# The last stage of a layer on eight cores, rewritten with features on partitions

## The diff under test

The last stage keeps features on partitions throughout. For each of 32 chunks of 128 features, two matmuls make the attention output of all 1024 tokens, and one VectorE operation adds bias and residual (read from the transposed input `xT_til`) and writes x2 as bf16. Each chunk is used as it is made: six matmuls with 512 columns add it to the mean (a matmul with 1/4096 in every place), to the LoRA ranks and to the first block of 128 output features. ScalarE squares it and VectorE adds the squares up. x2 is not normalised: the FFN runs on x2 itself, and its eviction adds the mean times the negative sum of each weight row and multiplies by the reciprocal deviation. Those row sums come from 32 matmuls with one column for each of the 32 output blocks, and for LoRA. The residual of the output is made again (attention output by two matmuls, x read a second time), so x2 does not go to DRAM. Weights have four buffers of one output block each. Several loads (output weights, LoRA, first weights, 13 chunks of x) are issued during the last head, into places that it does not use. The output is stored transposed, by ScalarE's queue. The parts of the diff below are cut to its core; the lines taken out are those of the last stage above.

```diff
--- before.py
+++ after.py
...
+
+        C = Carver(0, 16384)
         c_la = C.take(32 * 128, BF16).rearrange("p (c f) -> p c f", c=32)
+        c_x2b_hi = [C.take(TOK, BF16) for _ in range(16)]
+        c_ring = [C.take(TOK, F32) for _ in range(6)]
+        C = Carver(AB, AB + 4096)
+        c_wf = [C.take(32 * 128, BF16).rearrange("p (c f) -> p c f", c=32) for _ in range(2)]
+        C = Carver(a_x0, a_x0 + 3072 + 2304)
+        c_xE = [C.take(TOK, F32) for _ in range(3)]
+        c_woT = C.take(D, BF16)
+        C = Carver(a_x0 + 8192, a_x0 + 8192 + 4096)
+        c_xV = [C.take(TOK, F32) for _ in range(4)]
+        C = Carver(a_x0 + 8192, a_x0 + 8192 + 4096)
+        c_wf += [C.take(32 * 128, BF16).rearrange("p (c f) -> p c f", c=32) for _ in range(2)]
+
+        C = Carver(16384, AB)
         c_lb = C.take(D, BF16)
+        C = Carver(AB + 4096, a_x0)
+        c_x2b = [C.take(TOK, BF16) for _ in range(8)]
+        C = Carver(a_x0 + 3072 + 2304, a_x0 + 8192)
+        c_m = C.take(TOK, F32)
+        c_rs = C.take(TOK, F32)
+        C = Carver(a_x0 + 8192 + 4096, OS_BASE)
+        c_x2b += [C.take(TOK, BF16) for _ in range(8)]
+        c_x2b += c_x2b_hi
+        c_sq = [C.take(TOK, F32) for _ in range(2)]
+        c_acc = C.take(TOK, F32)
+        c_t1 = [C.take(512, F32) for _ in range(2)]
+        c_t2 = [C.take(512, F32) for _ in range(2)]
         c_hT = C.take(TOK, BF16)
...
+
+        c_outs = c_sq[0][:, 0:512], c_sq[0][:, 512:1024], c_sq[1][:, 0:512], c_sq[1][:, 512:1024]
+
+
+        def c_xT(i):
+            return c_xV[i] if i < 4 else c_xE[i - 4] if i < 7 else c_ring[(i - 7) % 6]
...
+            def load_xT(i):
+
+                slot = i if i < 7 else 7 + (i - 7) % 6
+                y.dma_start(out=c_xT(i).rearrange("p (a b) -> p a b", a=2),
+                            in_=bass.AP(d_xT, (i % 32) * 512, [[32 * 512, 128], [128 * 32 * 512, 2], [1, 512]])
+                            ).then_inc(s_xT[slot], 16)
+
+
+            y.wait_ge(pv_mm, NST * (NH - 1))
+            y.wait_ge(q_mm, 6 * NPAIR)
+            y.wait_ge(up_mm, 32 * NH)
+            for i in range(13):
+                load_xT(i)
+            for i in range(13, 64):
+                if i - 6 < 32:
+                    y.wait_ge(x2_ev, i - 6 + 1)
+                else:
+                    y.wait_ge(fr_ev, 2 * (i - 6 - 32 + 1))
+                load_xT(i)
+            for i in range(4):
...
+            def load_wf(o):
+                g.dma_start(out=c_wf[o % 4].rearrange("p c f -> p (c f)"),
+                            in_=bass.AP(d_wfT, o * (128 * 32 * 128), [[32 * 128, 128], [1, 32 * 128]])).then_inc(s_wf[o % 4], 16)
+
+
+            g.wait_ge(q_mm, 6 * NPAIR)
+            g.wait_ge(up_mm, 32 * NH)
+            g.wait_ge(sc_mm, 2 * NST * (NH - 1))
+            g.dma_start(out=c_woT, in_=d_woT.ap()).then_inc(s_wo, 16)
+            g.dma_start(out=c_la.rearrange("p c f -> p (c f)"), in_=d_laT.ap()).then_inc(s_la, 16)
+            load_wf(0)
+            load_wf(1)
+
+            g.wait_ge(sc_mm, 2 * NST * NH)
             g.dma_start(out=c_lb, in_=d_lbT.ap()).then_inc(s_lb, 16)
+            g.wait_ge(x2_ev, 4)
+            load_wf(2)
+            load_wf(3)
+            for o in range(4, 32):
+                g.wait_ge(nw_mm, o - 2)
+                load_wf(o)
...
+            for dc in range(32):
+                s.wait_ge(x2_ev, dc + 1)
+                if dc >= 2:
+                    s.wait_ge(sq2_add, max(dc - 2, 1))
+                s.activation(c_sq[dc % 2], c_x2b[dc], AF.Square).then_inc(sq2_rdy, 1)
+            s.wait_ge(mean_mm, 1)
+            s.copy(c_m, ps[:, 0:1024]).then_inc(m2_cp, 1)
+            s.wait_ge(var2, 1)
+            s.activation(c_rs, c_rs, AF.Sqrt).then_inc(std2, 1)
+            for i in range(64):
+                s.wait_ge(fo, i + 1)
+                s.dma_start(out=d_out[(i // 2) * 128:(i // 2) * 128 + 128, (i % 2) * 512:(i % 2) * 512 + 512],
+                            in_=c_outs[i % 4]).then_inc(s_out[i % 4], 16)
...
+            v.memset(sb_invd_bf[:, :], 1.0 / D).then_inc(a_set, 1)
+            v.tensor_tensor(sb_bres[:, :], sb_bo[:, :], sb_fb[:, :], ALU.add).then_inc(bres, 1)
...
+            def add_squares2(dc):
+                v.wait_ge(sq2_rdy, dc + 1)
+                if dc == 1:
+                    v.tensor_tensor(c_acc, c_sq[0], c_sq[1], ALU.add).then_inc(sq2_add, 1)
+                else:
+                    v.wait_ge(sq2_add, dc - 1)
+                    v.tensor_tensor(c_acc, c_acc, c_sq[dc % 2], ALU.add).then_inc(sq2_add, 1)
+
+            for dc in range(32):
+                v.wait_ge(op_mm, dc + 1)
+                v.wait_ge(s_xT[dc if dc < 7 else 7 + (dc - 7) % 6], 16 if dc < 7 else 16 * ((dc - 7) // 6 + 1))
+                v.scalar_tensor_tensor(c_x2b[dc], ps[:, 3072:4096], sb_bo[:, dc:dc + 1], c_xT(dc),
+                                       op0=ALU.add, op1=ALU.add).then_inc(x2_ev, 1)
+                if dc >= 2:
+                    add_squares2(dc - 1)
+            add_squares2(31)
+            v.wait_ge(m2_cp, 1)
+            v.scalar_tensor_tensor(c_rs, c_m, -1.0, c_m, op0=ALU.mult, op1=ALU.mult).then_inc(nmm2, 1)
+            v.wait_ge(nmm2, 1)
+            v.wait_ge(eq2_mm, 1)
+            v.scalar_tensor_tensor(c_rs, ps[:, 3072:4096], EPS, c_rs, op0=ALU.add, op1=ALU.add).then_inc(var2, 1)
+
+            def copy_sums(n):
+                v.wait_ge(nw_mm, n + 1)
+                v.tensor_copy(sb_nwf[:, n:n + 1], bank(7)[:, n:n + 1]).then_inc(nw_ev, 1)
+
+            v.wait_ge(std2, 1)
+            v.reciprocal(c_rs, c_rs).then_inc(rs2, 1)
+            copy_sums(0)
+            v.wait_ge(la_mm, 1)
+            v.wait_ge(nw_ev, 1)
+            v.scalar_tensor_tensor(c_acc, c_m, sb_nwf[:, 0:1], ps[:, 1024:2048], op0=ALU.mult, op1=ALU.add).then_inc(ht_a, 1)
+            v.wait_ge(ht_a, 1)
+            v.wait_ge(v_coef, 1)
+            v.tensor_scalar(c_hT, c_acc, scalar1=sb_coef[:, :], scalar2=None, op0=ALU.mult).then_inc(ht_ev, 1)
+            for o in range(32):
+                copy_sums(o + 1)
+                for j in range(2):
+                    n = 2 * o + j
+                    half = slice(j * 512, j * 512 + 512)
+                    if n >= 2:
+                        v.wait_ge(fo, n - 1)
+
+                    v.wait_ge(fr_mm, n + 1)
+                    v.wait_ge(bres, 1)
+                    v.wait_ge(s_xT[7 + (25 + o) % 6], 16 * ((25 + o) // 6 + 1))
+                    v.scalar_tensor_tensor(c_t2[j], bank(6), sb_bres[:, o:o + 1], c_xT(32 + o)[:, half],
+                                           op0=ALU.add, op1=ALU.add).then_inc(fr_ev, 1)
+
+                    v.wait_ge(ff_mm, n + 1)
+                    v.wait_ge(nw_ev, o + 2)
+                    v.scalar_tensor_tensor(c_t1[j], c_m[:, half], sb_nwf[:, o + 1:o + 2], bank((2 * o + 4) % 6 + j),
+                                           op0=ALU.mult, op1=ALU.add).then_inc(ff_a, 1)
+                    v.wait_ge(ff_a, n + 1)
+                    v.wait_ge(rs2, 1)
+                    v.tensor_tensor(c_t1[j], c_t1[j], c_rs[:, half], ALU.mult).then_inc(ff_b, 1)
+                    v.wait_ge(ff_b, n + 1)
+                    v.wait_ge(fr_ev, n + 1)
+                    if n >= 4:
+                        v.wait_ge(s_out[n % 4], 16 * (n // 4))
+                    v.tensor_tensor(c_outs[n % 4], c_t1[j], c_t2[j], ALU.add).then_inc(fo, 1)
...
+            def attention_out(dc):
+                if dc > 0:
+                    t.wait_ge(x2_ev, dc)
+                for j in range(2):
+                    mm = t.matmul(bank(6 + j), c_woT[:, dc * 128:dc * 128 + 128], b_osbf[:, j * 512:j * 512 + 512],
                                   start=True, stop=True)
                 mm.then_inc(op_mm, 1)
+
+            def use_x2(dc):
+
+                t.wait_ge(x2_ev, dc + 1)
+                for b, w, done in ((0, sb_invd_bf[:, :], mean_mm), (2, c_la[:, dc, :], la_mm), (4, c_wf[0][:, dc, :], None)):
+                    for j in range(2):
+                        mm = t.matmul(bank(b + j), w, c_x2b[dc][:, j * 512:j * 512 + 512], start=(dc == 0),
+                                      stop=(dc == 31 and b < 4))
+                    if dc == 31 and b < 4:
+                        mm.then_inc(done, 1)
+
+            t.wait_ge(s_wo, 16)
+            attention_out(0)
             t.wait_ge(s_la, 16)
+            t.wait_ge(s_wf[0], 16)
+            for dc in range(1, 32):
+                attention_out(dc)
+                use_x2(dc - 1)
+            use_x2(31)
+            t.wait_ge(sq2_add, 31)
+            for j in range(2):
+                mm = t.matmul(bank(6 + j), sb_invd[:, :], c_acc[:, j * 512:j * 512 + 512], start=True, stop=True)
+            mm.then_inc(eq2_mm, 1)
+
+            def row_sums(n):
+
+                if n == 0:
+                    t.wait_ge(var2, 1)
+                else:
+                    t.wait_ge(nw_ev, n)
                 for dc in range(32):
```

(239 more changed lines are left out.)

54 lines of the change are left out of this document (1 added, 53 removed).

## The program it belongs to

```python
o = jnp.einsum('bhqk,bhkv->bhqv', attn, v)
out = jnp.einsum('bhsv,Hv->bsH', o, Wo) + bo      # Wo: 4096 x 128
x = x + out                                        # called x2 below
y = (x - mean(x)) / sqrt(var(x) + 1e-5)            # over 4096 features
h = jnp.einsum('bsd,nrd->nbsr', y, lora_A)         # 8 x 16 ranks
lora_out = jnp.einsum('nbsr,nor->bso', h, lora_B * coef)
x = x + (y @ W.T + bias) + lora_out                # W: 4096 x 4096
```

## Baseline

| | |
|---|---|
| time, median of 3 executions | 5758.84 us (lowest 5758.02) |
| profiled execution: its own time | 5779.96 us |
| profiled execution: span of the slowest core | 5778.4 us |
| spans of the 8 cores | 5735.4 to 5778.4 us |
| mean granted TensorE clock of that core | 0.938 |
| TensorE busy, whole span | 90% |
| VectorE, ScalarE busy | 61%, 57% |
| chain of waits: TensorE, VectorE, issue, ScalarE, DMA | 77, 10, 5, 4, 3% |

### One profiled run, no edit

The page is one execution under the profiler, slowest core; times in us unless marked ns, Lnnn a source line. Parts: engine busy times, 40 slices in busy tenths (PEclk is TensorE's granted clock), DMA queues, the critical chain, the costliest instruction groups (busy, mean ns, idle before and its releaser), DMA issues.

```text
span 5778.4 us, 89103 instructions; the slowest of 8 cores (5735.4 to 5778.4 us)
## 1 busy us (share of the span) xinstructions
PE 5175.9 (90%) x30536; PEld 2252.8 (39%) x30536; DVE 3550.4 (61%) x4279; ACT 3279.1 (57%) x3923; POOL 109.8 (2%) x233
## 2 busy tenths in 40 slices
PE   6988888999999999999999999999999994366788
PEld 2433333444444444444444444444444431132333
DVE  4266766577776777777777777777776764431111
ACT  3045554667767677677677776767767773310000
POOL 0000000000000000000000000000000000000000
PEclk9999888899999999999999999999999996568999
DMA  8365553110110101101001011010010003445443
GB/s 136 62 107 96 89 93 67 23 37 6 32 35 5 35 15 23 35 5 35 15 23 35 5 35 31 7 37 15 23 35 5 14 1 93 118 88 95 109 110 109
DMA packets 72810, 279.56 MB, mean 48 GB/s; under 512 B 7347, under 2 KB 27956, under 8 KB 54580
## 3 DMA queue, kind: packets, MB, share of 16 engines
q0 software_dynamic: 29888, 148.39, 16.1%
q1 hardware_dynamic: 42486, 125.49, 6.5%
HBM read 380.80 MB, written 36.70 MB: 72 GB/s over the span
## 4 chain that ended last, share of the span: by engine, by line
PE 77%; DVE 10%; issue 5%; ACT 4%; DMA 3%; DVEq 0%; ACTq 0%; another core or an unknown queue 0%; POOL 0%; POOLq 0%
PE ps L1089 16%; PE ps L1075 16%; PE ps L1078 9%; PE ps L1175 8%; PE ps L1049 7%; PE ps L1043 7%; DVE arena L701 5%; PE ps L1025 5%; PE ps L1012 3%; DMA arena<-wffn_til 2%; PE ps L969 2%; ACT arena L646 2%; PE ps L958 1%; DVE arena L833 1%; DVE arena L722 1%
## 5 line engine op out<-in xcount | busy, mean ns | idle before, releaser
L646 ACT ACTIVATE arena<-ps,sb_negc_col 128x1024 bf16<-128x1024 f32 x2048 | 2169.7, 1111 | 1002.0 <-PE ps L1079 994.3
L858 DVE TENSOR_TENSOR arena<-arena 128x1024 f32<-128x1024 f32 x960 | 1176.0, 1225 | 101.5 <-DVE arena L856 2.3
L856 DVE TENSOR_TENSOR arena<-arena 128x1024 bf16<-128x1024 bf16 x960 | 663.2, 691 | 827.0 <-ACT arena L646 820.6
L1075 PE MATMUL ps<-arena 128*128 128x512 bf16 x4096 | 1084.1, 379 | 55.4 <-ACT arena L632 36.3
L1089 PE MATMUL ps<-arena 128*128 128x512 bf16 x4096 | 1065.3, 383 | 1.2 <-ACT arena L646 1.2
L1078 PE MATMUL ps<-arena 64*128 64x512 bf16 x2048 | 618.7, 382 | 0.0
L1079 PE MATMUL ps<-arena 64*128 64x512 bf16 x2048 | 618.7, 382 | 0.0
L969 PE MATMUL ps<-arena 128*128 128x512 bf16 (+1 forms) x2560 | 585.8, 393 | 12.1 <-DMA arena<-xT_til 12.1
L1175 PE MATMUL ps<-arena 128*128 128x512 bf16 x2048 | 467.5, 388 | 129.0 <-DMA arena<-wffn_til 127.9
L1089 PEld LDWEIGHTS ps<-arena 128*128 128x128 bf16 x4096 | 316.8, 97 | 681.0 <-issue 443.5
L1049 PEld LDWEIGHTS ps<-arena 128*128 128x128 bf16 x8192 | 502.5, 98 | 117.7 <-issue 1.8
(11 more groups left out here) (106 smaller groups left out, 2966.0 us busy)
## 6 DMA issues: line engine op xcount, KB each, us to landing
arena<-xT_til POOLq DMA_DIRECT2D x64, 1024.0 KB, 20.0
arena<-qcF_dram SPq DMA_DIRECT2D x32, 1536.0 KB, 8.2
arena<-wffn_til POOLq DMA_DIRECT2D x16, 2048.0 KB, 24.4
arena<-wqup_til POOLq DMA_DIRECT2D x16, 1152.0 KB, 11.1
arena<-x_own SPq DMA_DIRECT2D x8, 2048.0 KB, 15.2
x_dram<-arena SPq DMA_DIRECT2D x8, 2048.0 KB, 10.0
arena<-x_dram SPq DMA_DIRECT2D x8, 2048.0 KB, 29.4
out_c<-arena SPq DMA_DIRECT2D x64, 256.0 KB, 2.5
```

The source lines that it names most:

```text
L646: s.activation(b_P[n % 3][:, half * 1024:half * 1024 + 1024], ps[:, half * 1024:half * 1024 + 1024], AF.Exp, bias=sb_negc_col[:, h % 2:h % ...
L856: v.tensor_tensor(b_Ps, pa, pb, ALU.add).then_inc(p_add, 1)
L858: v.tensor_tensor(b_acc, b_acc, b_Ps, ALU.add).then_inc(acc_add, 1)
L1075: t.matmul(bank(j), kk[:, (4 * i + j) * 128:(4 * i + j) * 128 + 128], qn, start=True, stop=False)
```

## Forecast, written ahead of the run

The last stage was bounded by x loads in the first pass, then TensorE in the FFN: 95 + 10 + 487 + 5 + 6 = 603 us instead of 959, taking 5758.8 to 5403 us; range 5375 to 5460 us.

## On the chip

The kernel now needs 6.5% less time.

The kernel after takes 5383.16 and 5384.34 us, against 5758.0 to 5759.8 us before: 375 us less, a ratio of 0.9349 with a 95% interval of 0.9321 to 0.9376. In some executions of an eight-core program the cores of one die, or of both, show a lower granted clock and take longer (two of four of the kernel after, 5622 and 5627 us, and one of four of the kernel before, 6351 us); they are left out of every comparison here, and where a kernel ran mostly in that way, only cores of the die that kept its clock are compared.

A forecast was written before the change was run, and what follows sets the result against it.

The forecast's parts named there:

- three other terms: Last stage after the first pass: middle about 10 us, FFN on TensorE 487 us, clock recovery 5 us.
- Limited by those loads: First pass, 32 feature chunks: 95 us, set by 19 later x chunks arriving at 3.8 us each.
- VectorE at 2.6 us a chunk: First pass: two 1024-column VectorE operations per chunk, 1.225 us apiece, about 2.6 us with gaps, 83 us in all.
- Middle, 10 us: Between first pass and FFN: last sum of squares and variance, about 10 us, reciprocal mostly hidden behind the second output block.
- FFN, 487 us, and 5 us for the clock: FFN on TensorE alone: 2112 matmuls 456 us, 33 row-sum groups 31 us; clock recovery after the middle 5 us.
- The strongest way to a slower kernel: FFN: one-column matmuls drop the clock to 1.2 GHz, its 487 us double, kernel about 5890 us; slower by over 2%: 0.01.
- End, 6 us: After the FFN's matmuls: the last eviction and store, 6 us.

## Looking back

### Why the prediction was right, and which terms of it were not

**The main cause.** The 375 us (379.5 us of the last stage in the two profiled executions) are two gains, and the first does not need the second. The first is 144 us inside the FFN: before, both halves of a block's weights were fetched only after the block, seven waits of 14 to 25 us. With that order of waits changed alone, in the old layout, the FFN's stretch went from 600 to 456 us and the kernel from about 5759 to between 5616 and 5638 us. The second, some 235 us, is the new layout with its early loads: the way from attention to the FFN went from 356.8 to 83.0 us, 274 us less, of which the new FFN gives back 38 us in its matmuls and its tail (below). The runs split it once more. With the loads of the new last stage put off until attention has ended the kernel took 5426.75 us: that is 43 us above the kernel after, which is what the early loads bring, and 189 to 211 us below the old layout with its weights fetched earlier, which is what the layout itself brings, as it is written here.

The old way is a chain, one token tile after the other. One tile of it on the chain of waits of the kernel before (attention output L1144, bias and residual L918 and L921, sum shown as "issue", squares L532, normalising L686, then the transposes L958):

```profile
4955.26 3.59 PE ps L1144 x8
...
4959.14 4.44 DVE arena L918
...
4963.74 4.44 DVE arena L921
...
4968.44 3.46 issue
...
4972.17 3.72 ACT arena L532 x2
...
4977.32 2.42 DVE arena L686
4979.74 0.24 issue
4979.98 0.87 PE ps L958 x3
...
4991.50 3.58 PE ps L1144 x8
```

36.2 us for this tile: 3.6 of matmuls, two additions of 4.4, sum and squares in two passes of 3.5 and 3.7, the normalising pass of 2.4, and 11.8 from there to the next tile's first matmul, the 32 transposes; the rest is gaps between them. While VectorE or ScalarE works, TensorE stands. The window of the eight tiles (TensorE's busy time is the first figure after the length):

```profile
4847.00:5134.00 287.00, 107.04 (x320) 53.88 (x320) 133.85 (x192) 96.22 (x169) 0.00 (x0) 0.52 0.38 110
```

TensorE was busy for 107 of 287 us, and its granted clock was 0.52, close to its level of 1.2 GHz: eight matmuls of 512 columns took 3.59 us here, 0.45 us each, about twice the 0.216 us of the FFN. So the transposes are a third of the walk; two thirds are the serial steps of each tile. With features on partitions the same work goes chunk by chunk, with the engines beside each other: the 32 chunks take 76 us, and mean, LoRA ranks and the first FFN block are done in the same time. That it is this overlap, and not the lack of transposes, that makes most of the layout's gain is read from the traces; it was not run by itself, and neither was the old layout with two token tiles under way at once.

**The sum was close, but the first pass was held by another engine than forecast.** I had put the stage at 603 us; it took 581.5 us, and the time came out 19 us under my 5403 us. The first pass (the 32 chunks, from the attention output to x2) accounts for 19 us of that, and that the rest adds up to so little is luck: three other terms came out 4 to 5 us shorter and the end 9 us longer, which nearly cancels.

- *"Limited by those loads", 95 us for the first pass.* This is the step that failed. The pass took 76 us (4800.8 to 4877.1 us), with no wait for x. I had taken the landing time of one large transfer (2 MB in 15.2 us, 138 GB/s) for the rate at which x can come. That load had been issued 0.5 us after a 2 MB store of x2 (at 4968.71 and 4968.24 us in one tile), so the figure counted only about half of what was moving. In the new first pass the chunks of 512 KB have six buffers in turn; one is used every 2.33 us, 225 GB/s, and each lands 4.7 us after its issue in the median, so about two are in flight at a time:

  ```profile
  arena<-xT_til SPq DMA_DIRECT2D x24, 512.0 KB, 4.7
  ```

  Even with the additions nearly taken out, at 2.20 us a chunk, nothing waited for x; and with all early loads put off to the end of attention, the chunks from the ninth on again came every 2.33 us. The loads did hold the pass up to its seventh chunk there, so what the early loads save is the first arrival, 43 us.
- *VectorE at 2.6 us a chunk.* It was 2.33 us. The records of the two operations add up to 2.49 us, but each starts about 0.08 us before the record of the one before it ends, so there is less and not more than the sum. VectorE is the limit by little: with the additions cut to one column the step is 2.20 us, held by the eviction and the next chunk's matmuls, which share one pair of PSUM banks.
- *Middle, 10 us.* 6.0 us passed between the first pass's last matmuls (start 4877.1) and the first row sums (4883.1). The reciprocal of 6.55 us was hidden behind the second output block but for 1.24 us, as forecast.
- *FFN, 487 us, and 5 us for the clock.* 483.1 us. 2112 matmuls at 0.216 us are 456 us, just what the waitless FFN of the old layout took. The row sums (one-column matmuls that sum each weight row) add 26 us (0.78 us for 32, measured by taking 31 of 32 away, where I had reckoned 0.93 us); one short wait adds 1 us. The granted clock was 1.00 in the middle and all through the FFN, so the 5 us for its recovery were not paid. The strongest way to a slower kernel, row sums that let the clock fall, did not come about.
- *End, 6 us.* 15.4 us. I had counted one eviction, and four were left. The program issues the residual's matmul of output block 30 only after the last FFN matmuls, and VectorE stood idle for it for 5.08 us; then it evicts the last four half blocks (512 tokens of one output block) one behind the other, four operations and 3.1 us each, and the last store takes the rest. The next residual's matmul is done before VectorE comes to it:

  ```profile
  5366.57 0.75 DVE L920 SCALAR_TENSOR_TENSOR arena<-ps,sb_bres,arena 128x512 f32<-128x512 f32 x1 [5.08 <-PE ps L1150]
  ...
  5369.69 0.74 DVE L920 SCALAR_TENSOR_TENSOR arena<-ps,sb_bres,arena 128x512 f32<-128x512 f32 x1
  ```

  The new FFN thus gives back some 38 us of the gain: 27 in row sums and the short wait, 11 in the tail.

The Trainium skill, "TensorE: Matmul & The Clock Gate", section "Wait — 56ns, not 53.3ns?", says that the time from start to start of matmuls never falls below about 25 ns however few columns they have, and that a matmul of 512 columns takes 215.7 ns at full clock. The traces agree with both: 0.78 us for 32 one-column matmuls is 24 ns, and 6.91 us for 32 matmuls of 512 columns is 216 ns. The Trainium skill, "DMA: Bandwidth & Descriptors", section "Rules for kernel authors", advises to issue a DMA early and to wait for it late, so that its fixed setup cost overlaps. Here it was the whole arrival of the first loads that overlapped with the last head, and the kernel without early loads took 43 us more.

### What to carry to other kernels

Before a layout is rebuilt, look at the waits that an order of loads alone would remove: here they were 144 of the 375 us, and two moved lines took them away. In a serial chain of tiles, add up what each engine does in one tile: here the most visible step, the transposes, was a third, and the rest was that nothing overlapped. For a stream of loads take its rate from several transfers in flight, or bound it from both sides; the landing time of one transfer is no rate, above all where others moved beside it. At the end of a loop count all evictions that are left after the last matmul, and not one.

### What the runs showed of the hardware

A matmul with one column and a weight load of its own cost 24 to 25 ns in a full stream, though its record shows 163 ns; the record's length is no price here. Such a stream of 32 did not lower the granted clock, which stayed at 1.00 through the FFN with 33 of these groups. Two VectorE operations of 1024 columns in a row took 2.33 us where their records add up to 2.49 us. And loads issued all at once held each other up: with the early loads put off, the 1 MB of output weights, first in their queue, took 15.1 us to land, where an FFN weight block of 1 MB took 8.9 us in the median of the kernel after. The matmuls behind them, which need the LoRA and first FFN weights, waited until 4830 us, 30 us after attention.
